# Aggregation placed between the two halves of the projections, with chunk-wise waits in the first gram

### Which function is being tuned?

```python
z_l = einsum('bnd,ed->bne', h, W_lang)
z_g = einsum('bnd,ed->bne', h, W_grav)
v   = einsum('bnd,ed->bne', h, W_V)
zn  = z_l / maximum(norm(z_l), EPS)
A_l = maximum(einsum('bnd,bmd->bnm', zn, zn), 0.0) * not_eye
sq  = sum(z_g * z_g, -1, keepdims=True)
d2  = maximum(sq + swapaxes(sq, -1, -2) - 2.0 * einsum('bnd,bmd->bnm', z_g, z_g), 0.0)
A_g = exp(-d2 / (2.0 * sigma * sigma)) * not_eye
K   = w_l * row_stochastic(A_l * mask) + (1.0 - w_l) * row_stochastic(A_g * mask)
out = einsum('bnm,bmd->bnd', K, v)
y   = layernorm(x + einsum('bnd,ed->bne', out, W_O))
```

### What was edited?

In all iterations but the first and the last, the aggregates of g-1 now run between the fourth and the fifth projection of g+1. Projections five to eight then wait for the residual that frees their ring buffer, and the residuals of g-1 stand on VectorE after the split of the fourth projection, instead of at the start of the iteration after. The values of g no longer wait for a residual. The gram of the first graph of a group waits chunk by chunk for the halves that it reads, where before all eight splits were awaited ahead of the grams.

```diff
             def gram(g, parity, b, chunks):
                 out = gram_ps[:, b].rearrange("p a n -> p (a n)")
-                for c in chunks:
+                for n, c in enumerate(chunks):
+                    if b == 0:
+                        pe.wait_ge(t_hi_made, NT * g + RING + n + 1)
+                        pe.wait_ge(t_lo_made, NT * g + RING + n + 1)
...
             def grams(g, parity):
-                pe.wait_ge(t_hi_made, NT * (g + 1))
-                pe.wait_ge(t_lo_made, NT * (g + 1))
                 for b in range(GB):
                     gram(g, parity, b, GRAM_ORDER)
...
-            def projects(g, parity, after_setup=False):
+            def projects(g, parity, after_setup=False, between=None):
...
                 for t in range(NT):
-                    if t >= RING:
+                    if t == RING and between:
+                        between(g - DEPTH, parity)
+                    if t >= RING and between:
+                        pe.wait_ge(resid_made, GB * (g - DEPTH) + t - RING + 1)
+                    elif t >= RING:
                         pe.wait_ge(t_lo_made, NT * g + t - RING + 1)
...
(aggregates)
-                        pe.wait_ge(t_lo_made, NT * (g + DEPTH) + RING + b + 1)
+                        pe.wait_ge(t_lo_made, NT * (g + DEPTH) + b + 1)
...
(TensorE iteration)
-                    if before == 2:
-                        pe.wait_ge(resid_made, GB * (g - DEPTH) + b + 1)
-                    elif before == 1:
+                    if before:
                         pe.wait_ge(t_lo_made, NT * g + RING + b + 1)
...
+                    aggregates(g - 1, 1 - parity)
                 else:
-                    projects(g + 1, 1 - parity)
-                if before:
-                    aggregates(g - 1, 1 - parity)
+                    projects(g + 1, 1 - parity, between=aggregates if before else None)
...
(VectorE iteration)
                 if before == 2:
-                    for b in range(GB):
-                        residual(g - DEPTH, done, b)
                     bn(g - DEPTH, done, 0)
...
                 for t in range(NT):
                     split_t(g + 1, t)
+                    if before and t == RING - 1:
+                        for b in range(GB):
+                            residual(g - 1, (slot - 1) % XB, b)
                     if t == 4:
                         coefficients(g)
...
(VectorE last iteration)
-                for b in range(GB):
-                    residual(g - DEPTH, slot - DEPTH, b)
```

### Where does the old version spend its time?

One profiled execution on the slowest core, in us unless ns is written; L12 is line 12 of the kernel. 1 busy time (PEld: TensorE's weight loads), 2 busy tenths in 40 slices (PEclk: granted clock), 3 DMA queues, 4 the chain that ended last, 5 costly groups with the idle time before them and its releaser, 6 DMA issues.

```text
span 1201.8 us, 19478 instructions
## 1 busy us (share of the span) xinstructions
PE 1180.0 (98%) x6329; PEld 1016.3 (85%) x6329; DVE 897.6 (75%) x1785; ACT 461.2 (38%) x802; POOL 319.7 (27%) x888
## 2 busy tenths in 40 slices
PE   9999999999999999999999999999999999999993
PEld 8888888888888888888888888888888888888882
DVE  5557787778787777777777778777878777777777
ACT  4323433344433344433243443334443333443322
POOL 0012322123333123332222332222333312333222
PEclk9999999999999999999999999999999999999996
DMA  7100212323312323321322321232221233221112
GB/s 247 36 10 27 91 33 88 97 80 97 97 50 66 96 83 92 96 63 51 96 96 79 96 83 37 90 96 79 96 96 49 65 96 95 80 96 59 56 62 105
DMA packets 97028, 96.42 MB, mean 80 GB/s; under 512 B 54113, under 2 KB 54241, under 8 KB 96993
## 3 DMA queue, kind: packets, MB, share of 16 engines
q1 hardware_dynamic: 96992, 95.96, 26.0%
HBM read 62.19 MB, written 33.74 MB: 80 GB/s over the span
## 4 chain that ended last, share of the span: by engine, by line
PE 95%; DVE 2%; issue 1%; DMA 1%; POOL 1%; ACT 0%; SPq 0%; DVEq 0%; POOLq 0%
PE ring L306 44%; PE ring L334 10%; PE ring L332 10%; PE ring L333 10%; PE gram_ps L345 5%; PE gram_ps L347 5%; PE gram_ps L346 5%; PE xt_ps L313 5%; PE turn_ps L366 2%; DMA wg_raw<-in_L_gnn_W_grav 1%; DVE stats L853 0%; PE gram_ps L306 0%; DVE t_lo L655 0%; PE turn_ps L306 0%; DVE wo_raw L848 0%
## 5 line engine op out<-in xcount | busy, mean ns | idle before, releaser
L306 PE MATMUL ring<-xt_hi,u_hi 128*128 128x512 f32 x640 | 249.0, 389 | 0.0
L306 PE MATMUL ring<-xt_lo,u_hi 128*128 128x512 f32 x640 | 249.0, 389 | 0.0
L306 PE MATMUL ring<-xt_hi,u_lo 128*128 128x512 f32 x640 | 249.0, 389 | 0.0
L655 DVE TENSOR_TENSOR t_lo<-ring,t_hi 128x512 fp32r<-128x512 f32 x256 | 170.7, 688 | 98.9 <-ACT t_hi L515 98.8
L515 ACT ACTIVATE t_hi<-ring 128x512 fp32r<-128x512 f32 x256 | 149.5, 595 | 207.8 <-PE ring L306 204.9
L332 PE MATMUL ring<-wvo_hi,xt_hi 128*128 128x512 f32 x512 | 210.6, 411 | 0.0
L334 PE MATMUL ring<-wvo_hi,xt_lo 128*128 128x512 f32 x512 | 200.6, 392 | 0.0
L333 PE MATMUL ring<-wvo_lo,xt_hi 128*128 128x512 f32 x512 | 199.9, 390 | 0.0
L1005 POOL TENSOR_TENSOR root<-root 128x4 f32<-128x4 f32 x96 | 19.1, 199 | 615.0 <-DVE root L760 610.0
L515 ACT ACTIVATE v_hi<-ring 128x512 fp32r<-128x512 f32 x128 | 76.6, 598 | 208.8 <-PE ring L334 208.8
L345 PE MATMUL gram_ps<-t_hi,xt_hi 128*128 128x256 f32 x512 | 144.9, 283 | 1.5 <-DVE t_lo L655 1.5
(11 more groups left out here) (145 smaller groups left out, 1906.9 us busy)
## 6 DMA issues: line engine op xcount, KB each, us to landing
x_nodes<-in_x SPq DMA_DIRECT2D x64, 256.0 KB, 3.6
out_y<-x_nodes SPq DMA_DIRECT2D x64, 256.0 KB, 4.8
wl_raw<-coef_dram SPq DMA_DIRECT2D x31, 512.0 KB, 4.1
wo_raw<-in_x SPq DMA_DIRECT2D x32, 256.0 KB, 3.5
wv_raw<-in_x SPq DMA_DIRECT2D x32, 256.0 KB, 3.5
out_y<-wo_raw SPq DMA_DIRECT2D x32, 256.0 KB, 4.9
out_y<-wv_raw SPq DMA_DIRECT2D x32, 256.0 KB, 3.5
wg_raw<-scale_dram SPq DMA_DIRECT2D x31, 256.0 KB, 4.8
```

The source lines that it names most:

```text
L306: last = nc.tensor.matmul(out, lhsT, rhs, start=(n == 0), stop=(n == len(pairs) - 1))
L655: return nc.vector.tensor_tensor(out, whole, hi.bitcast(F32), ALU.subtract)
```

### How fast was the old version?

| | before |
|---|---|
| time, median of 3 runs | 1203.77 us (1203.38 to 1203.87) |
| time of the profiled execution | 1204.01 us |
| its span | 1201.8 us |
| TensorE (PE) busy | 1180.0 us, 98% |
| VectorE (DVE) busy | 897.6 us, 75% |
| ScalarE (ACT) busy | 461.2 us, 38% |
| GpSimd (POOL) busy | 319.7 us, 27% |
| granted TensorE clock, mean | 0.992 |

### What did the forecast say?

TensorE, busy for 98% of the span, was taken to set the time; 0.59 us in 30 groups gave +17.7 us, less about 1 us in one group, some +16.7 us: 1220 us, between 1212 and 1225.

### Did it help?

Slower: a run takes 1.5% more time than it did.

The changed kernel takes 1222.15 us (median of 4 runs, 1221.53 to 1222.25) against 1203.82 us for the kernel before in the same session. The ratio is 1.0151, 95% interval 1.0134 to 1.0169: 18.3 us slower. The profiled execution spans 1220.1 us in place of 1201.8 us; the granted clock is 0.993, before 0.992.

What follows compares the result with a forecast made beforehand.

Steps and rivals of the forecast that it cites:

- the price of a seam: Between last projection and grams: without an aggregate the grams slip 1.66 us, less 1.07 us of chunks, 0.59 us in 30 groups.
- TensorE sets the time, and the amount of its work is the same: On TensorE: busy for 98% of the span, no wait of any size in a steady group, total work unchanged.
- Some 1 us back in the group that had waited before: In the one group whose gram directly follows its projections and waited 1.5 us for t_lo: about 1 us saved.
- The coefficients, moved back by 2.72 us together with the fifth projection: On VectorE: shifted by 2.72 us, sixth split just in time, seventh perhaps 0.1 us late, inside the same slip.
- The residuals' new place is free: On VectorE: four residuals take 2.48 us, with room between fourth and fifth t_lo; the other new waits should be met.
- The rival, that the 1.07 us of chunks cover the last split: At the grams: every wait covered, single 1.5 us wait gone, 1202.6 us; chances given only as faster 0.03, same 0.05.

### Why was the prediction right?

The prediction was 1220 us in a range of 1212 to 1225 us, and slower with a chance of 0.92; the kernel takes 1222.15 us, 18.3 us more than before. One term of its sum, the price of a seam, was 0.07 us too small for each group.

**The main cause.** TensorE's grams need the split of the last projection: ScalarE copies its high half out of PSUM, then VectorE subtracts that to make the low half. This is done 1.52 us after TensorE has left the projection, in both kernels alike. The twelve aggregate matmuls used to stand behind the last projection, 2.72 us of work that covered the split; the change moved them to the middle of the eight projections. Now only the three chunks that the first gram can do without the last low half stand there, 1.07 us. That leaves 0.45 us; the matmul that waited starts 0.15 us after the split is done, and the one behind it is 0.07 us late again: 0.67 us by this sum. Measured, the distance between two groups grew from 35.69 to 36.34 us, 0.656 us before rounding, 30 times. With the new order but no chunk-wise waits, so with no cover at all, the distance was 37.42 us and the time 1256.07 us. With three chunks of another graph as further cover, and VectorE's coefficients (its row sums and factors) moved out of the way, the distance was 35.69 us again and the time 1202.21 us, in the new order.

**TensorE sets the time, and the amount of its work is the same.** Right: the same 6329 matmuls, 98% busy before and after, and every loss shows one to one in the span.

**The price of an uncovered seam, read from the one group without an aggregate: the grams slip by 1.66 us, less 1.07 us of chunks, 0.59 us for a group.** The mechanism was right; the term was 0.07 us short. With the new order and no chunk-wise waits a group lost 1.73 us, and in the changed kernel 0.656 us. A late matmul of a chunk is not only late: its record lasts 0.35 us and the next one follows 0.19 us behind it, not 0.12 us. The one waiting group of the kernel before showed this too, and the sum took only the wait from it:

```profile
84.11 0.35 PE L345 MATMUL gram_ps<-t_hi,xt_hi 128*128 128x256 f32 x1 [1.50 <-DVE t_lo L655]
84.30 0.28 PE L346 MATMUL gram_ps<-t_lo,xt_hi 128*128 128x256 f32 x1
```

The sum said +16.7 us, 1.6 us too few: the 30 groups cost 19.7 us and not 17.7, and 0.4 us of these 2.0 came back because the setup happened to end earlier.

**Some 1 us back in the group that had waited before.** Right: 1.07 us. With the chunk-wise waits alone, in the old order, the first long piece of the chain began 1.04 us earlier and the kernel took 1202.78 us against 1203.95 us.

**The coefficients, moved back by 2.72 us together with the fifth projection, make the seventh split perhaps 0.1 us late, inside the same slip.** Right that it stays inside, but too small: in the changed kernel the third chunk, which reads the seventh split, starts at 591.84, 0.27 us later than undisturbed matmuls would bring it, the restart of the second chunk included. With the coefficients ahead of the fifth split the time was 1222.68 us, no shorter. But they are a second delay that hides behind the first: with three chunks of another graph done ahead of the wait for the last split, 0.31 us a group stayed (1212.05 us), at the chunks that read the sixth and seventh split, and these went when the coefficients moved too. The two do not add; the later one counts.

**The residuals' new place is free.** Right: VectorE adds the aggregates to x right after the fourth split, with 2.36 us of idle VectorE behind them, and the eight projections with the aggregate still take 16.32 us without a gap. No split that TensorE waits for comes later by them. At the start of the iteration VectorE now waits 1.60 us for the first two grams where it waited 1.28 us.

**The rival, that the 1.07 us of chunks cover the last split and the kernel ends at 1202.6 us.** It would have needed a split that is done within 1.07 us. It takes 1.52 us: 0.60 us of ScalarE's copy and 0.69 us of VectorE's subtraction, one behind the other, and the rest is hand-over. A busy VectorE does not explain it: with the coefficients out of the way VectorE was idle before the last split, and it took 1.53 us.

**A cost of the added wait instructions** was not part of the prediction and does not show here: in the old order they left the distance at 35.69 us.

### What carries over to other kernels?

Work that looks movable on a saturated engine may be the cover of a hand-over. Before it moves, take from the timeline how long the next consumer's operand takes after the producer leaves the engine (here 1.52 us), and add what the restart costs (here 0.15 us to the start of the waiting matmul and 0.07 us behind it). Then take what the engine still has to do in that time once the work is gone (here 1.07 us). The difference, 0.67 us by these figures and 0.656 us measured, times the number of rounds, is the loss; without the restart it would be 0.45 us, a third too little. Two delays at one seam hide each other: with the larger cured, look for the next one before judging the cure.

### What did the runs show that had not been expected?

The profile hides such losses. Of the 18.3 us, 15.9 us were booked as busy TensorE (1180.0 to 1195.9 us), and the waits of TensorE list nothing between projections and grams, since matmul records overlap: a record of 0.28 us every 0.12 us swallows a delay of up to 0.16 us. The same loss showed as a wait only when the coefficients had been moved ahead of the fifth split, so that the three chunks ran in one go: 0.44 us where 0.66 us were lost. The Trainium skill, in "Perfetto Trace Analysis", section "Tensor Engine Instruction (MATMUL, LD_WEIGHTS)", says that the end of a TensorE record is estimated and not observed, and that its start is the operand's prefetch. This case agrees as far as it shows: the records of 0.28 us reach past the start of the next one, and only the starts and the distance between groups gave the whole loss.

A matmul released by a late wait pays about 0.07 us on top: the next one starts 0.19 us behind it, where others follow after 0.12 us. In the kernel after, weight loads (PEld) around the fourth chunk:

```profile
592.04 0.19 PEld L350 LDWEIGHTS gram_ps<-t_hi,xt_lo 128*128 128x128 f32 x1
592.50 0.19 PEld L348 LDWEIGHTS gram_ps<-t_hi,xt_hi 128*128 128x128 f32 x1 [0.27 <-issue]
592.60 0.19 PEld L349 LDWEIGHTS gram_ps<-t_lo,xt_hi 128*128 128x128 f32 x1
```

The load of the released matmul starts at 592.50, 0.03 us ahead of it, where that of the next starts 0.12 us ahead (592.60 for the matmul at 592.72): the load came late as well. That this late load is what costs the 0.07 us is a reading of these rows; no run tried it by itself. The Trainium skill, in "TensorE: Matmul & The Clock Gate", section "Architectural detail: the array is 16× 32×32, not 1× 128×128", says that a matmul can begin before its weight load is complete; the trace agrees as far as its records go, with 0.03 us between the starts and a load record of 0.19 us.
